# Two early sums beside an item, over fewer items, and longer loop bodies

## The chip, the cores and the metric

The kernel runs on one core of a Trainium2 chip. The metric is the time of one execution in device microseconds (us). Three runs before the change gave a median of 4777.93 us. The core's engines are named as in the profile: PE is TensorE (PEld its weight loads), DVE VectorE, ACT ScalarE, POOL GpSimd, SP SyncE.

## The reference

Two graph layers with a residual and a layer norm each, on 6250 nodes of width 128 and 206,250 edges sorted by destination. The change lies in the second one:

```python
edge_index = jnp.stack([src, dst])
x = _layernorm(x + _L0_gnn_ref(x, src, dst, W, a_left, a_right), axis=-1)
msg = jnp.concatenate([x[col], edge_attr, edge_t], axis=1)      # row, col = src, dst
agg = jax.ops.segment_sum(msg, row, num_segments=x.shape[0])
out = 0.5 * (agg @ Wm + bm) + (x @ Wr + br)
x = _layernorm(x + out, axis=-1)
```

The edges come sorted by destination, but this sum runs over their sources.

## The kernel before, in words

The program has five stages: `setup_stage`, `first_layer_stage` (the first graph layer), `record_stage`, `sum_stage` and `norm_store_stage`. The last but two and the last but one matter here.

Work is cut into items of 512 edges (`IT`), four tiles of 128 edges each. All edges of an item lie in one block of 128 destination nodes. There are K = 453 items; a few of them are short or empty.

**The record stage** makes a record of 129 words for each edge: the edge's share of the second layer (already multiplied by the weights) and the number of its source node. For each item, SyncE loads the edges' numbers, their destinations spread over all partitions, and their features (`load`, lines 805 to 816). It reuses one of six slots (`SLOTS`), so it waits until the records of six items earlier have been scattered (`sp.wait_ge(scattered[s], moved)`). ScalarE and VectorE build one-hot matrices and the places of the records; TensorE ranks the edges by source block (lines 951 to 956) and makes the records (lines 966 and 967); ScalarE copies them out of PSUM (line 887). GpSimd scatters them to a table in memory, one indirect DMA for each of up to four tiles (`scatter`, line 857). The place of a record is sorted by source block: 49 blocks of 128 source nodes.

**A sum** loads 512 consecutive records of one source block, builds a one-hot matrix of the source within the block, multiplies on TensorE (four matmuls of 128x128 in f32) and adds the result to the block's rows of `g.sums`.

The records of the first `TURN` items are kept apart from those of the items after. The sums over the early part need no later record, so they run inside the record stage, one beside each of the items from `FIRST_SUM` on; 246 of them (`KE`). SyncE's part is `load_early` (lines 818 to 824): it reads the start of the sum's records from a table with a register load (`value_load`, line 822), waits until the buffer is free, and issues the DMA. The buffers `sums.rec` have six slots:

```python
e0 = sp.value_load(g.e0t[0:1, EARLY_SRC, bass.ds(m, 1)], min_val=0, max_val=E)
at_least(sp, s_sum, m - SLOTS + 1)
sp.dma_start(sums.rec[:, s, :, :], g.rec_d[bass.ds(e0, IT), :].rearrange("(p j) w -> p j w", p=P)).then_inc(rec_in[s], 16)
```

VectorE's part are lines 1103, 1108 and 1115, ScalarE's lines 918 and 922, TensorE's line 987. All of them are called through `with_sums`, which runs `step` (the item) and `beside` (the sum) one after the other on each engine. The sum of step m is added two steps later (line 1115).

**The late sums**, 303 of them (`KL`), run in `sum_stage`, when no scatter is left: the same work with loads from SyncE and GpSimd in turn. In all 549 sums are done, early and late.

**The order** of the work is written by hand. Each engine has a list of its own, made by the helper `rounds`: a hardware loop (`Fori`) whose body holds two rounds of six items, that is 12 items a turn, and rests written out one after another. On SyncE the items 207 to 221 and 450 to 452 are written out, the items 222 to 449 run in 19 turns of 12.

Of the kernel before, what the change touches and what calls it, by code (L numbers as in the profile page):

```python
# [34 lines left out]
EC = -(-(E + IT) // (P * 16)) * 16  # L35
EP = EC * P
SLOTS = 6
DEPTH = 3


K = -(-(E // IT + NB - DEPTH) // SLOTS) * SLOTS + DEPTH
KC = K + 2 * SLOTS
LAG = 6
CHUNK = EC // 4
TURN = 33 * SLOTS
FIRST_SUM = 34 * SLOTS + DEPTH
KE = TURN + NB - 1
KL = K - TURN + NB - 1
LATE = E + IT
assert EC % 4 == 0 and KE % SLOTS == 0 and KE <= K - FIRST_SUM and KL % SLOTS == DEPTH and FIRST_SUM >= TURN + SLOTS  # L50
DIGIT = 6
PACK = 4
PACKED_ONES = sum(1 << DIGIT * n for n in range(PACK))
REST = 16
OUT = float(1 << KC.bit_length())
WRITTEN = NB // (2 * SLOTS) * 2
assert WRITTEN * SLOTS + DEPTH > NB
# [32 lines left out]
def at_least(eng, s, n):  # L90

    if not isinstance(n, int) or n > 0:
        eng.wait_ge(s, n)
# [7 lines left out]
LOOPS = (K - DEPTH) // SLOTS  # L101


def rounds(eng, n, first, work, begin=0):

    with eng.Fori(begin // 2, n // 2) as pair:
        i = pair * 2
        for c in range(first, first + 2 * SLOTS):
            work(i, c)
    if n % 2:  # L110
        for c in range(first, first + SLOTS):
            work(n - 1, c)


def skewed(eng, step, loops=LOOPS):

    for c in range(DEPTH):
        step(0, c)
    rounds(eng, loops, DEPTH, step)
    for c in range(DEPTH, 2 * DEPTH):  # L120
        step(loops, c)


def ahead(eng, work, loops=LOOPS):

    for c in range(SLOTS):
        work(0, c)
    rounds(eng, loops - 1, SLOTS, work)
    for c in range(SLOTS, SLOTS + DEPTH):
        work(loops - 1, c)  # L130


def item(i, c, count=K):

    return not isinstance(i, int) or 0 <= i * SLOTS + c < count


def setup_stage(nc, g, xt, w, wt, a2, src_h, dst_h):


    with ExitStack() as ctx:
# [177 lines left out]
        def _(dve):  # L319
            chain = [0]  # L320

            def link(ins):

                chain[0] += 1
                ins.then_inc(s_chain, 1)
                dve.wait_ge(s_chain, chain[0])
# [84 lines left out]
            link(nc.vector.tensor_copy(turn[:, :], g.iota[:, 0:KC + 1]))  # L411
            link(nc.vector.tensor_scalar(turn[:, :], turn[:, :], REST.bit_length() - 1, None, ALU.arith_shift_right))
            link(nc.vector.tensor_scalar(rests[:, :], turn[:, :], spare[:, 0:1], None, ALU.min))
            link(nc.vector.tensor_tensor(nth[:, :], rests[:, 1:KC + 1], rests[:, 0:KC], ALU.subtract))
            link(nc.vector.scalar_tensor_tensor(nth[:, :], nth[:, :], OUT, rests[:, 0:KC], ALU.mult, ALU.subtract))
            link(nc.vector.tensor_tensor(nth[:, :], nth[:, :], g.iota[:, 0:KC], ALU.add))
            nc.vector.tensor_scalar(past[:, DST, :], nth[:, 0:KC], col[:, 0:1], None, ALU.is_ge).then_inc(s_col, 1)
            dve.wait_ge(s_it, 1)
            link(nc.vector.scalar_tensor_tensor(e0f[:, DST, :], nth[0:1, 0:KC], float(IT), ps[1][0:1, 0:KC], ALU.mult, ALU.add))
            link(nc.vector.tensor_scalar(ends[:, 0:1], e0f[:, DST, TURN:TURN + 1], float(E), None, ALU.min))  # L420
            nc.vector.tensor_scalar(ends[:, 1:2], ends[:, 0:1], -1.0, float(LATE + E), ALU.mult, ALU.add).then_inc(s_turn, 1)
# [303 lines left out]
def record_stage(nc, g, meta_h, dst_h, feat_h):  # L725


    with ExitStack() as ctx:
# [55 lines left out]
        def with_sums(eng, step, beside):  # L784

            begin = FIRST_SUM - DEPTH
            for k in range(-LAG, WRITTEN * SLOTS + DEPTH):
                step(0, k)
            rounds(eng, begin // SLOTS - 2, DEPTH, step, WRITTEN)
            for k in range(FIRST_SUM - 2 * SLOTS, FIRST_SUM + 2 * SLOTS):  # L790
                step(0, k)
                beside(0, k - FIRST_SUM)

            def both(i, c):
                step(i, c)
                beside(i - begin // SLOTS, c - DEPTH)

            rounds(eng, LOOPS, DEPTH, both, begin // SLOTS + 2)
            for c in range(DEPTH, 2 * DEPTH):
                both(LOOPS, c)  # L800

        @block.sync
        def _(sp):
            def load(i, c):
                s, k = c % SLOTS, i * SLOTS + c
                again = not isinstance(i, int) or c >= SLOTS
                moved = sp.value_load(g.moved[0:1, bass.ds(k - SLOTS, 1)], min_val=16, max_val=16 * CH * KC) if again else None
                e0 = sp.value_load(g.e0t[0:1, DST, bass.ds(k, 1)], min_val=0, max_val=EP - IT)
                if again:
                    sp.wait_ge(s_src, k - SLOTS + 1)  # L810
                    sp.wait_ge(s_rec, k - SLOTS + 1)
                    sp.sem_inc(s_free, 1)
                    sp.wait_ge(scattered[s], moved)
                sp.dma_start(meta[:, s, :, :], meta_h[bass.ds(e0, IT), :].rearrange("(j p) w -> p j w", p=P)).then_inc(edge_in[s], 16)
                sp.dma_start(dsts[:, s, :], dst_h[bass.ds(e0, IT)].unsqueeze(0).to_broadcast([P, IT])).then_inc(edge_in[s], 16)
                sp.dma_start(feat[0:FE, s, :], feat_h[:, bass.ds(e0, IT)]).then_inc(edge_in[s], 16)

            def load_early(i, c):
                if not item(i, c, KE):
                    return  # L820
                s, m = c % SLOTS, i * SLOTS + c
# [4 lines that stand above are left out]
            begin = FIRST_SUM - DEPTH  # L826
            for k in range(SLOTS):
                load(0, k)
            rounds(sp, begin // SLOTS - 2, SLOTS, load)
            for k in range(begin - SLOTS, begin + 3 * SLOTS):  # L830
                load_early(0, k - FIRST_SUM)
                load(0, k)

            def both(i, c):
                load_early(i - begin // SLOTS, c - DEPTH)
                load(i, c)

            rounds(sp, LOOPS - 1, SLOTS, both, begin // SLOTS + 2)
            for c in range(SLOTS, SLOTS + DEPTH):
                both(LOOPS - 1, c)  # L840
            last = [(k % SLOTS, sp.value_load(g.moved[0:1, k:k + 1], min_val=16, max_val=16 * CH * KC)) for k in range(K - SLOTS, K)]
            for s, moved in last:
                sp.wait_ge(scattered[s], moved)
                sp.sem_inc(s_pass, 1)
# [23 lines left out]
        def _(act):  # L868
# [41 lines left out]
            def beside(i, c):  # L910
# [11 lines left out]
                nc.scalar.activation(sums.hot[:, u, 0:EARLY, :], sums.apart[:, c % 2, :, :], ACT.Relu, scale=-1.0, bias=1.0).then_inc(s_hot_a, 1)  # L922

            with_sums(act, step, beside)

        @block.tensor
        def _(pe):
# [45 lines left out]
            def beside(i, c):  # L973
# [14 lines left out]
                mm.then_inc(s_sum, 1)  # L988

            with_sums(pe, step, beside)  # L990

        @block.vector
        def _(dve):

            def step(i, c):
# [22 lines left out]
                if old:  # L1018

                    dve.wait_ge(s_ranked, k)  # L1020
                    at_least(dve, s_base, k - 1)
                    if isinstance(k, int) and k - 1 == TURN:
                        nc.vector.tensor_copy(g.base[:, :], g.base_late[:, :]).then_inc(s_switch, 1)
# [72 lines left out]
            def beside(i, c):  # L1096
# [13 lines left out]
                if b is not None:  # L1110
# [4 lines left out]
                    nc.vector.tensor_tensor(g.sums[:, b, :], g.sums[:, b, :], ps_a[v][:, 0:D].unsqueeze(1), ALU.add).then_inc(s_acc, 1)  # L1115

            with_sums(dve, step, beside)


# [256 lines left out]
```

## Time and profile before

| | |
|---|---|
| median of 3 runs | 4777.93 us (4771.79 to 4778.01) |
| the profiled execution | 4773.54 us, span 4771.9 us |
| busy share of the span | TensorE 70%, VectorE 62%, ScalarE 58%, GpSimd 69% |
| record stage | about 2210 to 4386 us of the span |
| early sums | from 3146 us on, 246 of them |
| late sums | about 4386 to 4738 us, 303 of them |
| scatters (line 857) | 1639, 1628.2 us busy, 993 ns each |

How to read it. The span runs from the first to the last instruction; the profiled execution's own time is a little longer than its span. Busy time of an engine counts its operations, not its register, branch and DMA-issuing instructions. SyncE does nothing but issue, so it has no busy time; its DMA issues stand in the rows in order of time with the time that each took, under the name SPq. What lies between two such rows is register work, checks and waits. "Idle before" in brackets is the time for which the engine had nothing running just before a row, and what ended it; "issue" means that the profile names no cause.

### The profile page before, as it was taken

What the parts mean: (1) busy time and instruction counts of PE and PEld (TensorE: products, weight loads), DVE (VectorE), ACT (ScalarE), POOL (GpSimd) and SP (SyncE); (2) the same over time, 40 slices, a digit from 0 to 9 for tenths busy, and PEclk for the clock granted to TensorE, in tenths of its full rate; (3) what the DMA queues carried; (4) which work ended last, traced back from release to release, by engine and by line L of the source; (5) the groups of instructions that cost most, each with busy time, mean ns of one, the idle gap of its engine ahead of it and who ended that gap; (6) DMA issues with size and microseconds to landing.
All of it is one profiled execution on the core that took longest, in us unless ns stands there. A gap on an engine that the chain in (4) does not pass through costs nothing. (4 is left out here: it accounts for less than half of the span.)

```text
span 4771.9 us, 152390 instructions
## 1 busy us (share of the span) xinstructions
PE 3342.9 (70%) x32248; PEld 3001.4 (63%) x32249; DVE 2973.9 (62%) x15118; ACT 2769.2 (58%) x7055; POOL 3294.5 (69%) x3453
## 2 busy tenths in 40 slices
PE   4667676766666776666876666676677776776996
PEld 3656666655655666565665556566666666666886
DVE  6676666776666666666754444456555555555777
ACT  1666665666555565555644444356555555555898
POOL 1777777777777777775777777777777777776221
PEclk7777767777677666777887888899888899888998
DMA  4322222222222222223565566577888888886776
GB/s 109 58 53 54 54 52 54 54 53 54 54 55 55 54 55 54 54 54 79 141 138 138 135 142 139 133 175 182 184 183 185 182 185 181 184 185 166 230 232 189
DMA packets 771039, 563.33 MB, mean 118 GB/s; under 512 B 555405, under 2 KB 568660, under 8 KB 770448
## 3 DMA queue, kind: packets, MB, share of 16 engines
q1 hardware_dynamic: 653600, 302.72, 32.8%
q0 software_dynamic: 116976, 256.48, 19.1%
q14 instruction: 422, 3.46, 0.2%
q8 instruction: 41, 0.67, 0.1%
HBM read 445.32 MB, written 115.33 MB: 117 GB/s over the span
## 5 line engine op out<-in xcount | busy, mean ns | idle before, releaser
L857 POOL DMA_INDIRECT records<-rec,to x1639 | 1628.2, 993 | 542.2 <-issue 461.7
L544 POOL DMA_INDIRECT rows<-node_table,meta x1639 | 1575.9, 962 | 520.4 <-issue 464.7
L967 PE MATMUL ps_g<-wm,feat 128*128 128x128 f32 x3624 | 931.7, 344 | 0.0
L627 PE MATMUL ps_o<-rows,wgt 128*128 128x130 f32 x3624 | 764.5, 376 | 101.3 <-DVE wgt L718 97.9
L880 ACT ACTIVATE apart<-dsts,nid 128x512 bf16<-128x512 int32 x453 | 326.4, 720 | 800.7 <-DMA feat<-feat_h 800.4
L627 PEld LDWEIGHTS ps_o<-rows,wgt 128*128 128x128 f32 x3624 | 653.9, 270 | 122.1 <-DVE wgt L718 117.0
L609 PE MATMUL ps_x<-identb,rows 128*128 128x128 bf16 x3624 | 387.3, 271 | 487.1 <-DMA rows<-node_table,meta 454.3
L966 PE MATMUL ps_g<-first,hot_t 128*128 x5436 | 694.9, 242 | 0.0
L1015 DVE TENSOR_SCALAR rel<-meta,b 128x4 f32<-128x4 int32 x453 | 122.0, 269 | 898.7 <-DMA feat<-feat_h 831.3
L967 PEld LDWEIGHTS ps_g<-wm,feat 128*128 128x128 f32 x3624 | 660.6, 227 | 0.0
L609 PEld LDWEIGHTS ps_x<-identb,rows 128*128 128x128 bf16 x3624 | 295.3, 123 | 562.8 <-DMA rows<-node_table,meta 519.8
L559 ACT ACTIVATE apart<-iotab,rel 128x128 bf16<-128x128 bf16 x1812 | 576.8, 389 | 69.3 <-DVE rel L651 69.3
L667 DVE CUSTOM_DVE_ANT_0 seen<-ps_x,hot_t 128x512 bf16<-128x512 f32 x453 | 313.2, 691 | 434.9 <-PE ps_x L609 292.7
L951 PE MATMUL ps_p<-of,tri 128*128 128x200 bf16 x453 | 125.0, 276 | 627.6 <-DVE of L1056 623.6
L966 PEld LDWEIGHTS ps_g<-first,hot_t 128*128 128x128 bf16 x5436 | 501.9, 110 | 42.8 <-issue 0.3
L951 PEld LDWEIGHTS ps_p<-of,tri 128*128 128x128 bf16 x453 | 45.1, 100 | 703.4 <-DVE of L1056 610.1
L579 ACT ACTIVATE hot_t<-ps_t 128x512 bf16<-128x512 bf16 x453 | 269.7, 595 | 221.9 <-PE ps_t L600 196.1
L1193 PE MATMUL ps_a<-rec,hot 128*128 128x128 f32 x2424 | 327.8, 290 | 40.2 <-DVE hot L1222 40.0
L574 ACT ACTIVATE sc<-sc 128x4 f32<-128x4 f32 x453 | 93.0, 205 | 435.0 <-DVE sc L686 380.6
L1193 PEld LDWEIGHTS ps_a<-rec,hot 128*128 128x128 f32 x2424 | 298.2, 193 | 69.9 <-DVE hot L1222 32.2
L718 DVE SCALAR_TENSOR_TENSOR wgt<-sc,hot 128x512 f32<-128x512 f32 x453 | 310.7, 686 | 0.0
L883 ACT ACTIVATE hot_t<-apart 128x512 bf16<-128x512 bf16 x453 | 285.2, 630 | 16.7
(227 smaller groups left out, 6627.0 us busy)
## 6 DMA issues: line engine op xcount, KB each, us to landing
dsts<-dst_h SPq DMA_DIRECT2D x453, 256.0 KB
rec3e<-records SPq DMA_DIRECT2D x246, 258.0 KB
feat<-feat_h SPq DMA_DIRECT2D x453, 128.0 KB
rec<-records SPq DMA_DIRECT2D x152, 258.0 KB, 3.1
rec<-records POOLq DMA_DIRECT2D x151, 258.0 KB, 3.0
rows<-node_table,meta POOLq DMA_INDIRECT x1639
records<-rec,to POOLq DMA_INDIRECT x1639
meta<-meta_h SPq DMA_DIRECT2D x907, 4.0 KB
```

The costliest lines, as they stand in the source:

```text
L544: pool.indirect_dma_start(out=rows[:, s, j, :], out_offset=None, in_=g.table_d, in_offset=bass.IndirectOffsetOnAxis(ap=meta[:, s, j, 0:1], ...
L559: apart_j = nc.scalar.activation(apart[:, j, :], g.iotab[:, :], ACT.Abs, bias=rel[:, c % 2, j:j + 1])
L609: mm = nc.tensor.matmul(ps_x[u][:, j * P:(j + 1) * P], parts[:, h:h + 1].to_broadcast([P, P]), g.identb[:, :], start=h == 0, stop=h == 1)
L627: mm = nc.tensor.matmul(ps_o[u][:, 0:SW], wgt[:, u, j, :], rows[:, (c - 2) % SLOTS, j, 0:SW], start=j == 0, stop=j == CH - 1)
L667: nc.vector.tensor_tensor_reduce(seen[:, v, :], ps_x[v][:, :], hot_t[:, v, :], 1.0, 0.0, ALU.mult, ALU.max, mx[:, v, 0:1]).then_inc(s_max, 1)
L718: nc.vector.scalar_tensor_tensor(wgt[:, u, :, :], sc[:, u, 3, :].unsqueeze(2).to_broadcast([P, CH, P]), MOST, hot[:, (c - 2) % DEPTH, :, : ...
L857: pool.indirect_dma_start(out=g.rec_d, out_offset=bass.IndirectOffsetOnAxis(ap=to[:, s, j:j + 1], axis=0), in_=rec[:, s, j, :], in_offset= ...
L880: nc.scalar.activation(apart[:, :], dsts[:, c % SLOTS, :], ACT.Abs, bias=g.nid[:, bass.ds(k, 1)], scale=-1.0).then_inc(s_apart, 1)
L883: nc.scalar.activation(hot_t[:, c % 2, :], apart[:, :], ACT.Relu, scale=-1.0, bias=1.0).then_inc(s_hot_t, 1)
L966: nc.tensor.matmul(to_j, hot_t[:, u, j * P:(j + 1) * P], g.parts[:, bass.ds(b, 1), h, :], start=h == 0, stop=False)
L967: mm = nc.tensor.matmul(to_j, feat[:, s, j * P:(j + 1) * P], g.wm2[:, :], start=False, stop=True)
L1193: mm = nc.tensor.matmul(ps_a[u][:, 0:D], hot[:, u, j, :], rec[:, s, j, 0:D], start=j == EARLY, stop=j == EARLY - 1)
```

## The change

Three things change. `TURN` goes from item 198 to item 276, so more records belong to the early part: 324 early sums and 225 late ones in place of 246 and 303. `FIRST_SUM` goes from item 207 to item 291, and from there on each item has two sums beside it (`EACH`), so the 84 items 207 to 290 have none any more. And in the part with sums the loops have eight rounds in their body, 48 items a turn (`LONG`), on every engine but GpSimd, whose loop has no sums in it. On SyncE the items 291 to 305 and 450 to 452 are written out, and the items 306 to 449 run in three turns.

```diff
-TURN = 33 * SLOTS
-FIRST_SUM = 34 * SLOTS + DEPTH
+TURN = 46 * SLOTS
+EACH = 2
+FIRST_SUM = 48 * SLOTS + DEPTH
...
+LONG = 8
...
-def rounds(eng, n, first, work, begin=0):
-
-    with eng.Fori(begin // 2, n // 2) as pair:
-        i = pair * 2
-        for c in range(first, first + 2 * SLOTS):
+def rounds(eng, n, first, work, begin=0, per=2):
+
+    turns = (n - begin) // per
+    with eng.Fori(0, turns) as turn:
+        i = turn * per + begin if begin else turn * per
+        for c in range(first, first + per * SLOTS):
             work(i, c)
-    if n % 2:
-        for c in range(first, first + SLOTS):
-            work(n - 1, c)
+    for c in range(first, first + (n - begin - turns * per) * SLOTS):
+        work(begin + turns * per, c)
...
-            rounds(eng, begin // SLOTS - 2, DEPTH, step, WRITTEN)
-            for k in range(FIRST_SUM - 2 * SLOTS, FIRST_SUM + 2 * SLOTS):
+            rounds(eng, begin // SLOTS - 4, DEPTH, step, WRITTEN)
+            for k in range(FIRST_SUM - 4 * SLOTS, FIRST_SUM + 2 * SLOTS):
                 step(0, k)
-                beside(0, k - FIRST_SUM)
+                for n in range(EACH):
+                    beside(0, EACH * (k - FIRST_SUM) + n)
 
             def both(i, c):
                 step(i, c)
-                beside(i - begin // SLOTS, c - DEPTH)
-
-            rounds(eng, LOOPS, DEPTH, both, begin // SLOTS + 2)
+                for n in range(EACH):
+                    beside((i - begin // SLOTS) * EACH, EACH * (c - DEPTH) + n)
+
+            rounds(eng, LOOPS, DEPTH, both, begin // SLOTS + 2, 2 if eng is nc.gpsimd else LONG)
...
             def both(i, c):
-                load_early(i - begin // SLOTS, c - DEPTH)
+                for n in range(EACH):
+                    load_early((i - begin // SLOTS) * EACH, EACH * (c - DEPTH) + n)
                 load(i, c)
 
-            rounds(sp, LOOPS - 1, SLOTS, both, begin // SLOTS + 2)
+            rounds(sp, LOOPS - 1, SLOTS, both, begin // SLOTS + 2, LONG)
```

SyncE's list, in its loop with sums, before: the early load of a sum (lines 822 and 824, `e0t` is the table of starts), then the beginning of the item's own load (line 807, `moved` is the count of scatters to wait for).

```order
L822 ISA
L822 TENSOR_LOAD e0t
L822 ISA x2
L93 REGISTER_ALU
L824 ISA [waits se_sum]
L824 DMA rec3e<-records 128x516
L807 ISA
L807 TENSOR_LOAD moved
L807 ISA x2
```

After the change, at the same place; six lines further down in the file, so that line 822 is now 826, 824 is 828 and 807 is 811.

```order
L826 ISA
L826 TENSOR_LOAD e0t
L826 ISA x2
L95 REGISTER_ALU
L828 ISA [waits se_sum]
L828 DMA rec3e<-records 128x516
L826 ISA
L826 TENSOR_LOAD e0t
L826 ISA x2
L95 REGISTER_ALU
L828 ISA [waits se_sum]
L828 DMA rec3e<-records 128x516
```

The six rows of an early load stand there twice, one after the other, and the item's own load comes behind the second one. The body of SyncE's loop goes from row 593 to row 804 of its list before and from row 653 to row 1765 after.

TensorE's list, in its loop with sums, before: the end of an item (line 967) and its sum (line 987).

```order
L967 MATMUL ps_g1<-wm2,feat 128x128
L982 REGISTER_ALU
L987 MATMUL ps_y0<-rec3e,hot3e 128x128 [waits se_acc,se_hot_b]
L987 MATMUL ps_y0<-rec3e,hot3e 128x128
L987 MATMUL ps_y0<-rec3e,hot3e 128x128 [waits se_hot_a]
L987 MATMUL ps_y0<-rec3e,hot3e 128x128
```

After, where line 967 is 973 and line 987 is 993:

```order
L973 MATMUL ps_g1<-wm2,feat 128x128
L988 REGISTER_ALU
L993 MATMUL ps_f0<-rec3e,hot3e 128x128 [waits se_acc,se_hot_b]
L993 MATMUL ps_f0<-rec3e,hot3e 128x128
L993 MATMUL ps_f0<-rec3e,hot3e 128x128 [waits se_hot_a]
L993 MATMUL ps_f0<-rec3e,hot3e 128x128
L988 REGISTER_ALU
L993 MATMUL ps_f1<-rec3e,hot3e 128x128 [waits se_acc,se_hot_b]
L993 MATMUL ps_f1<-rec3e,hot3e 128x128
L993 MATMUL ps_f1<-rec3e,hot3e 128x128 [waits se_hot_a]
L993 MATMUL ps_f1<-rec3e,hot3e 128x128
```

A second sum of four matmuls into another of the three banks stands behind the first one; nothing else on TensorE moved.

## Rows read from the trace of the kernel before

**Rows 1.** Table of stages: us, busy us (instructions) by engine, clock, DMA share, GB/s.

```profile
2400.00:3140.00 740.00, 491.14 (x4611) 437.06 (x4612) 339.92 (x2005) 308.54 (x523) 565.25 (x571) 0.81 0.61 138
3160.00:4355.00 1195.00, 857.98 (x8712) 801.51 (x8712) 696.70 (x3872) 709.96 (x1452) 894.71 (x901) 0.90 0.83 184
4386.00:4732.00 346.00, 321.84 (x2380) 292.77 (x2380) 262.66 (x1193) 308.90 (x895) 81.17 (x151) 0.98 0.74 230
```

**Rows 2.** GpSimd in order of time: start, us, what ran, idle before.

```profile
3588.44 0.98 POOL L857 DMA_INDIRECT records<-rec,to  x1 [2.34 <-DVE rec L1062]
...
4381.85 0.98 POOL L857 DMA_INDIRECT records<-rec,to  x1 [0.30 <-issue]
```

**Rows 3.** SyncE's waits, plain stretch, then with sums: us, times, longest.

```profile
SPq L814 <- DMA records<-rec,to: 211.2, 114, 3.4
...
SPq L814 <- DMA records<-rec,to: 5.1, 5, 1.6
```

**Rows 4.** SyncE in order of time, the middle of a turn.

```profile
3707.66 0.38 SPq L814 DMA_DIRECT2D meta<-meta_h  x1
...
3708.70 0.49 SPq L816 DMA_DIRECT2D feat<-feat_h  x1
3710.14 0.34 SPq L824 DMA_DIRECT2D rec3e<-records  x1
3712.11 0.38 SPq L814 DMA_DIRECT2D meta<-meta_h  x1
```

**Rows 5.** SyncE in order of time, two items across a turn.

```profile
4284.95 0.39 SPq L814 DMA_DIRECT2D meta<-meta_h  x1
...
4294.00 0.39 SPq L814 DMA_DIRECT2D meta<-meta_h  x1
```

**Rows 6.** SyncE in order of time, line 814 at the anchors.

```profile
3147.94 0.38 SPq L814 DMA_DIRECT2D meta<-meta_h  x1
...
3560.85 0.38 SPq L814 DMA_DIRECT2D meta<-meta_h  x1
...
3638.68 0.40 SPq L814 DMA_DIRECT2D meta<-meta_h  x1
...
4348.77 0.38 SPq L814 DMA_DIRECT2D meta<-meta_h  x1
...
4356.77 0.38 SPq L814 DMA_DIRECT2D meta<-meta_h  x1
```

**Rows 7.** SyncE in order of time, written-out items.

```profile
3140.91 0.38 SPq L814 DMA_DIRECT2D meta<-meta_h  x1
...
3143.83 0.38 SPq L814 DMA_DIRECT2D meta<-meta_h  x1
...
3183.55 0.38 SPq L814 DMA_DIRECT2D meta<-meta_h  x1
...
3187.75 0.38 SPq L814 DMA_DIRECT2D meta<-meta_h  x1
...
3191.78 0.38 SPq L814 DMA_DIRECT2D meta<-meta_h  x1
```

**Rows 8.** The records' tile, line 1217: ns, first and last start.

```profile
L1217 DVE TENSOR_SCALAR rel<-rec,b x303: 221/229/319, 4388.9 to 4735.5; 128x4 f32<-128x4 f32 x152
```

**Rows 9.** All engines in order of time, one sum from load to end.

```profile
3705.70 0.34 SPq L824 DMA_DIRECT2D rec3e<-records  x1
...
3713.54 0.23 DVE L1015 TENSOR_SCALAR rel<-meta,b 128x4 f32<-128x4 int32 x1 [2.01 <-DMA feat<-feat_h]
...
3715.43 0.26 PE L951 MATMUL ps_p<-of,tri 128*128 128x200 bf16 x1 [0.99 <-DVE of L1056]
...
3717.60 1.06 PE L987 MATMUL ps_y<-rec3e,hot3e 128*128 128x128 f32 x8
```

**Rows 10.** DMA issues of the plain stretch.

```profile
dsts<-dst_h SPq DMA_DIRECT2D x163, 256.0 KB
```

**Rows 11.** Waits in the stretch with sums: us, times, longest.

```profile
DVE rel L1015 <- issue: 67.1, 19, 5.0
```

More of the change, by code:

```diff
@@ L49 @@
 LATE = E + IT
-assert EC % 4 == 0 and KE % SLOTS == 0 and KE <= K - FIRST_SUM and KL % SLOTS == DEPTH and FIRST_SUM >= TURN + SLOTS
+assert EC % 4 == 0 and KE % SLOTS == 0 and KE <= EACH * (K - FIRST_SUM) and KL % SLOTS == DEPTH and FIRST_SUM >= TURN + SLOTS
 DIGIT = 6
@@ L830, in _ @@
             for k in range(begin - SLOTS, begin + 3 * SLOTS):
-                load_early(0, k - FIRST_SUM)
+                for n in range(EACH):
+                    load_early(0, EACH * (k - FIRST_SUM) + n)
                 load(0, k)
             def both(i, c):
-                load_early(i - begin // SLOTS, c - DEPTH)
+                for n in range(EACH):
+                    load_early((i - begin // SLOTS) * EACH, EACH * (c - DEPTH) + n)
                 load(i, c)
-            rounds(sp, LOOPS - 1, SLOTS, both, begin // SLOTS + 2)
+            rounds(sp, LOOPS - 1, SLOTS, both, begin // SLOTS + 2, LONG)
             for c in range(SLOTS, SLOTS + DEPTH):
```

## The prediction

> **What bounds the kernel now.** I read the page first: TensorE, the busiest engine, is at 70% of the span, so the limit has to be found stage by stage. Then I read a table of stages [rows 1], and for the two engines that could set the pace of the record stage, GpSimd and SyncE, their waits and their rows in order of time. The change touches the second half of the record stage (items with an early sum beside them) and the late sum stage. The table has a stretch of each: a plain stretch of the record stage, the stretch with sums, the late sums.
>
> GpSimd issues the scatters of line 857. The counts in [rows 1] give 740 / 571 = 1.296 us per scatter in the plain stretch and 1195 / 901 = 1.326 us with sums. One scatter and its overhead are 1.29 us from start to start [rows 2], so GpSimd sets the pace of the plain stretch and loses a little over 2% in the other. SyncE is the other side. Before its line 814 it must wait until the scatters of six items earlier have landed. That wait ends a stall 114 times in the plain stretch, for 211.2 us in all, but only 5 times, for 5.1 us, with sums [rows 3]. There SyncE waits for nothing; it is busy issuing. In the middle of a loop turn an item takes it 4.45 us, from one line 814 at 3707.66 to the next at 3712.11 [rows 4], and the same figure comes back item after item. Once in twelve items, where its loop turns, the item takes 4294.00 - 4284.95 = 9.05 us [rows 5], 4.6 more than its 4.45. After such a turn GpSimd runs dry, as at 3588.44 where it sits idle 2.34 us until VectorE's line 1062 [rows 2]. So with sums **SyncE's own instructions set the pace**, at 4.9 us per item, closely followed by GpSimd.
>
> **The change part by part.** The anchors are the starts of line 814 for items 207, 291, 306, 450 and 452 (counted along the line's rows): 3147.94, 3560.85, 3638.68, 4348.77 and 4356.77 us [rows 6].
>
> *Items 207 to 290 lose their sum.* They took 412.9 us. At GpSimd's pace of the plain stretch they take 1.296 / 1.326 of it, 403.5: **-9 us**.
>
> *An added early load on SyncE.* The listing shows that each item gets a second copy of the rows of lines 822 to 824: a register load from memory, its checks, a wait and a DMA. What it costs can be read: line 816 ends at 3708.70 + 0.49 = 3709.19, line 824 starts at 3710.14 and takes 0.34 [rows 4], together 0.95 + 0.34 = 1.29 us. In code written out without a loop, an item without a sum takes 3143.83 - 3140.91 = 2.92 us and two with a sum 3187.75 - 3183.55 = 4.20 and 3191.78 - 3187.75 = 4.03 us [rows 7], so the load adds 1.28 or 1.11; 1.1 us is the lower bound. The upper one is 1.5: the 1.44 from 816 to 824, and a little for the waits of a fuller queue. I take 1.29, since it comes from the same loop code. Nothing hides it: SyncE has no idle time there.
>
> *Items 306 to 449* run in SyncE's loop before and after. They took 710.1 us with 11 turns inside. Without the turns an item takes (710.1 - 11 x 4.6) / 144 = 4.58. After: 144 x (4.58 + 1.29) = 845.3, and three turns of 48 items have two jumps back, 9.2 us, 854.5 in all: **+144 us**. The saving on turns, nine of them or 41 us, is in this figure.
>
> *Items 291 to 305* are written out now. They took 77.8 us, two turns included; 15 items at 4.1 + 1.1 = 5.2, the rates of written-out code [rows 7], take 78: **0**. *Items 450 and 451*: 8.0 us, now 10.4: **+2**.
>
> *The end of the stage.* The last scatter started at 4381.85 [rows 2], 25 us after the last line 814, because GpSimd had a queue of items then. When SyncE is slower than GpSimd by a whole us per item there is none: the data of an item is ready about 13 us after its line 814 (5 us for the transfers, then the work of three engines), and four scatters follow, about 18 us in all: **-7 us**.
>
> *The late stage* loses 78 of its 303 sums. Line 1217 runs 303 times from 4388.9 to 4735.5 [rows 8], 346.6 / 302 = 1.148 us each: **-89.5 us**. Rate and limits of that stage stay, with TensorE and ScalarE both over 85% busy in it [rows 1].
>
> The other engines have room for a second sum at 5.87 us an item. TensorE works on item and sum from 3715.43 to 3718.66 [rows 9], 3.23, and a second sum adds the 1.06 us of line 987: 4.29. The plain stretch has 163 items [rows 10], 740 / 163 = 4.54 us each, and the stretch with sums 242 (its 1452 instructions of ScalarE, six an item), 4.94 each. ScalarE is busy 308.5 / 163 = 1.89 us an item without and 710.0 / 242 = 2.93 with a sum [rows 1], so two make 4.0; VectorE goes from 2.09 to 2.88 and to 3.7. GpSimd needs 901 / 242 x 1.296 = 4.83. Of the transfers' share, 0.61 x 4.54 = 2.8 us and 0.83 x 4.94 = 4.1 us, a load is 1.3: 5.4 of 5.87 is 0.92, high, but within a turn it is 4.1 / 4.58 = 0.90 now.
>
> Sum: -9 + 0 + 144 + 2 - 7 - 89.5 = **+40.5 us**. The profiled execution took 4773.5 us (its span is 4771.9), 4.4 below the median of the runs, so it comes to 4814 and the median to 4777.9 + 40.5 = **4818 us**.
>
> *A rule on the turns.* In the loop with sums VectorE stops too, 19 times for 67.1 us with nothing that the trace names as the cause [rows 11]. The listing gives SyncE 212 rows for a turn with sums (593 to 804) and 140 without. The Trainium skill (Advanced Engine Details and Errata, Sequencer and Instruction Queues) says that an engine's instruction cache holds two lines of 256 instructions, more on TensorE. By that rule a turn of 48 items, 1113 rows, is never held, and if each stretch of code as long as today's turn cost what a turn costs today, the sum would be about +104 us instead of +40.5 (the first rival). The trace speaks against that reading: items written out one after another, which are never held either, run at 4.0 to 4.2 us [rows 7].
>
> **The rivals.**
> *Fetch, slower still.* The stops come with the amount of code and not with the jump. Then 1113 / 212 = 5.25 stops of 4.6 us per turn, 72 us for three turns against the 9 counted: 4818 + 63 = 4881. For it: the stops are there on two engines. Against it: [rows 7].
> *The six buffers of the early records, slower still.* They now hold the sums of three items, not six. SyncE must wait at item k for the first sum of item k - 3. From line 824 of an item at 3705.70 through VectorE's line 1015 at 3713.54 to the end of its sum at 3718.66 are 13.0 us [rows 9]; with the second load ahead of the item's own, 14.3, against 3 x 5.87 = 17.6. It decides if transfers get later by over 3 us, or if TensorE stays at half clock. At 19 us an item takes 6.3: 4818 + 62 = 4880.
> *Faster: SyncE's issuing is hidden.* If most of SyncE's gaps were waits that the trace doesn't name, a second load would fall into them. GpSimd's pace of 4.83 us would hold: items 306 to 449 take 144 x 4.83 = 695.5, -15 in place of +144, and the whole comes to 4818 - 159 = 4659. It decides where a load adds less than 0.3 us. For it: two engines are close to the limit now. Against it: the 1.1 to 1.3 us in code with no loop [rows 7], and a rate that is 4.45 us again and again with no wait in it [rows 3, 4].
> *The change doesn't do what it says*: the listing shows both loads and both sums in every item, so this has no chance of its own.
>
> **How the numbers follow.** The forecast has 0.77. Its own range comes from the cost of a load: at 1.1 us it is 4818 - 27 = 4791, at 1.5 it is 4848; the smaller terms (start, end, turns) may add 15 us on either side, 4776 to 4863. The fetch rival has 0.07, the buffers 0.08, the faster case 0.08. The range of 4772 to 4876 takes in the forecast and part of the two slower rivals, and leaves out the faster case. A change of 0.2%, 9.6 us, is about what can be told from none. Faster by more than that: the faster case and 0.03 of the forecast, 0.11. Within it: 0.08 of the forecast, a load that costs 0.95 to 1.08 us, or the like from the smaller terms. Slower: 0.66 of the forecast and both slower rivals, 0.81. Gain and loss meet where a load costs 1.01 us (144 x 0.28 = 40.5).
>
> **What would show it.** Right: line 814 comes every 5.8 to 5.95 us from item 306 on, with two starts of line 824 some 1.3 us apart, SyncE shows no wait, GpSimd waits about 1 us per item on average, and the late stage is 258 us long. Wrong: items at 4.9 us (SyncE was not the limit), waits of SyncE for TensorE's sums (the buffers), or gaps of 4 us inside a turn (fetch). A late stage that loses less than 80 us would break the gain side.

## The result, and the profile after

The changed kernel took a median of 4831.99 us (4827.3 to 4835.82, four runs) against 4776.93 us of the kernel before (4771.79 to 4778.01, four runs): the ratio is 1.0117 with the interval 1.0099 to 1.0134, 55.1 us slower. The forecast was 4818 us, slower, with SyncE's own instructions as the cause. In the changed program the lines of this part stand a few lines lower: 814 is now 818, 815 and 816 are 819 and 820, 824 is 828, 857 is 863, 1015 is 1021, 1062 is 1068, 1217 is 1223.

The profiled execution took 4835.82 us with a span of 4834.0 us. The first view is its table of stages, with the columns of [rows 1]: the plain stretch, the stretch with two sums an item, the late sums.

```profile
2400.00:3140.00 740.00, 480.39 (x4609) 428.06 (x4606) 340.88 (x2020) 309.87 (x530) 565.81 (x569) 0.83 0.61 138
3570.00:4500.00 930.00, 704.78 (x6887) 665.50 (x6888) 587.49 (x3132) 626.60 (x1411) 582.86 (x589) 0.92 0.81 199
4537.00:4780.00 243.00, 224.94 (x1668) 205.47 (x1668) 185.22 (x836) 216.37 (x627) 56.05 (x105) 0.99 0.74 229
```

The plain stretch is as it was. In the second one GpSimd starts a scatter every 930 / 589 = 1.58 us, where it started one every 1.326 with one sum and 1.296 with none. No engine is near full there: TensorE, the busiest, is busy for 76% of the stretch after 72% before, and the transfers' share is 0.81 after 0.83. Something that the busy columns don't show sets the pace.

SyncE in order of time, line 818 at the five anchors of [rows 6]:

```profile
3154.72 0.38 SPq L818 DMA_DIRECT2D meta<-meta_h  x1
...
3555.67 0.38 SPq L818 DMA_DIRECT2D meta<-meta_h  x1
...
3639.87 0.38 SPq L818 DMA_DIRECT2D meta<-meta_h  x1
...
4501.77 0.39 SPq L818 DMA_DIRECT2D meta<-meta_h  x1
...
4512.29 0.39 SPq L818 DMA_DIRECT2D meta<-meta_h  x1
```

Items 306 to 449 took 4501.77 - 3639.87 = 861.9 us, where they had taken 710.1. The records' tile, line 1223, as in [rows 8]:

```profile
L1223 DVE TENSOR_SCALAR rel<-rec,b x225: 221/229/333, 4537.3 to 4795.2; 128x4 f32<-128x4 f32 x113
```

The 225 late sums take 257.9 us after 346.6, so the late stage gave back what it was to give. The loss lies in SyncE's loop. Two items of it in order of time, from the middle of a turn, as in [rows 4] (x2 is two loads in one row):

```profile
3651.64 0.39 SPq L818 DMA_DIRECT2D meta<-meta_h  x1
3652.22 0.36 SPq L819 DMA_DIRECT2D dsts<-dst_h  x1
3652.68 0.51 SPq L820 DMA_DIRECT2D feat<-feat_h  x1
3654.12 1.58 SPq L828 DMA_DIRECT2D rec3e<-records  x2
3657.36 0.38 SPq L818 DMA_DIRECT2D meta<-meta_h  x1
...
3723.57 1.68 SPq L819 DMA_DIRECT2D dsts<-dst_h  x1
...
3918.25 0.38 SPq L818 DMA_DIRECT2D meta<-meta_h  x1
...
3928.26 0.39 SPq L818 DMA_DIRECT2D meta<-meta_h  x1
```

The item takes 5.72 us, where one with a single load took 4.45. The pair of loads lasts 1.58 us and one issue 0.34, so the second starts 1.24 us after the first. The fourth place is an item of the same loop body in which the issue of line 819 takes 1.68 us in place of 0.36. The last two rows are an item across the loop's jump: 10.01 us.

The waits between 3560 and 4500 us, SyncE's own and then two of other engines (us in total, times, longest):

```profile
SPq L828 <- PE ps_f L993: 4.4, 6, 1.4
SPq L818 <- DMA records<-rec,to: 1.5, 1, 1.5
```

```profile
DVE rel L1021 <- DMA feat<-feat_h: 276.6, 147, 4.5
...
POOL records L863 <- issue: 222.3, 511, 6.9
POOL records L863 <- DVE rec L1068: 126.4, 82, 6.1
```

SyncE waited 5.9 us in all. The engines behind it wait for the data that it asks for: VectorE for the feature transfer in 147 items, GpSimd for VectorE's records. A scatter on GpSimd that follows another at once has 0.30 us ahead of it; taking 0.30 from each of the 511 leaves 69 us, and with the 126.4 GpSimd waits 195 us over the stretch's 158 items, 1.2 us an item. So the profile has a loop that is always issuing and a chain of engines that always waits for it.

### The profile page after: what moved, and what is told of

Read it like the earlier page. It is cut to its first block and busy times, and to the rows that moved or that the text cites. A ratio compares the mean times of both kernels' runs of the same rounds, so it can differ in the third digit from the quotient of the medians.

```text
span 4834.0 us, 151909 instructions
## 1 busy us (share of the span) xinstructions
PE 3403.1 (70%) x32248; PEld 3062.6 (63%) x32249; DVE 2975.0 (62%) x15118; ACT 2766.9 (57%) x7055; POOL 3275.5 (68%) x3414
## 3 DMA queue, kind: packets, MB, share of 16 engines
q0 software_dynamic: 113856, 246.18, 17.9%
## 5 line engine op out<-in xcount | busy, mean ns | idle before, releaser
L973 PE MATMUL ps_g<-wm,feat 128*128 128x128 f32 x3624 | 958.3, 353 | 0.0
L629 PE MATMUL ps_o<-rows,wgt 128*128 128x130 f32 x3624 | 782.6, 382 | 94.0 <-DVE wgt L720 88.8
L629 PEld LDWEIGHTS ps_o<-rows,wgt 128*128 128x128 f32 x3624 | 671.1, 276 | 114.4 <-DVE wgt L720 107.7
L611 PE MATMUL ps_x<-identb,rows 128*128 128x128 bf16 x3624 | 400.1, 277 | 472.9 <-DMA rows<-node_table,meta 449.1
L972 PE MATMUL ps_g<-first,hot_t 128*128 x5436 | 713.8, 246 | 0.5 <-issue 0.5
L973 PEld LDWEIGHTS ps_g<-wm,feat 128*128 128x128 f32 x3624 | 682.3, 234 | 0.0
L611 PEld LDWEIGHTS ps_x<-identb,rows 128*128 128x128 bf16 x3624 | 306.0, 126 | 548.6 <-DMA rows<-node_table,meta 515.0
L972 PEld LDWEIGHTS ps_g<-first,hot_t 128*128 128x128 bf16 x5436 | 515.1, 112 | 49.0 <-issue 1.9
L566 ACT ACTIVATE hot<-apart 128x512 bf16<-128x512 bf16 x453 | 285.2, 629 | 14.3
L893 ACT ACTIVATE rec<-ps_g 128x512 f32<-128x512 f32 x453 | 263.3, 581 | 31.2 <-PE ps_g L973 30.7
```

What stands on the lines that cost most here:

```text
L566: nc.scalar.activation(hot[:, c % DEPTH, :, :], apart[:, :, :], ACT.Relu, scale=-1.0, bias=1.0).then_inc(s_hot, 1)
L611: mm = nc.tensor.matmul(ps_x[u][:, j * P:(j + 1) * P], parts[:, h:h + 1].to_broadcast([P, P]), g.identb[:, :], start=h == 0, stop=h == 1)
L629: mm = nc.tensor.matmul(ps_o[u][:, 0:SW], wgt[:, u, j, :], rows[:, (c - 2) % SLOTS, j, 0:SW], start=j == 0, stop=j == CH - 1)
L972: nc.tensor.matmul(to_j, hot_t[:, u, j * P:(j + 1) * P], g.parts[:, bass.ds(b, 1), h, :], start=h == 0, stop=False)
L973: mm = nc.tensor.matmul(to_j, feat[:, s, j * P:(j + 1) * P], g.wm2[:, :], start=False, stop=True)
```

## The experiments

Three theories were to be told apart: SyncE's own instructions set the pace of the part with two sums; the second load's transfer, or TensorE and the buffers behind it, do; or the length of the code does. Each ratio below is against the kernel before, run on the same chip beside it.

**Long bodies alone.** The kernel after with one sum an item, in the places of the kernel before, and turns of 48 items kept.

```diff
-TURN = 46 * SLOTS
-EACH = 2
-FIRST_SUM = 48 * SLOTS + DEPTH
+TURN = 33 * SLOTS
+EACH = 1
+FIRST_SUM = 34 * SLOTS + DEPTH
```

> The kernel before with the bodies of 48 items alone: one early sum beside each of the items 207 to 452, 303 late sums. Theory A (SyncE's own instructions set the pace of the stretch with sums; without its turns an item takes it 4.58 us, less than GpSimd's 4.83): GpSimd sets the pace then, about 30 us fewer than before, some 4747 us (4735 to 4760). If a long body costs fetches all along it: 4777 or more.

Measured: 4753.88 us, ratio 0.9945 (0.9924 to 0.9966). The half of the change that lengthens the loops is a gain by itself, of 0.55%, so the loss belongs to the other half, two sums beside each of fewer items. SyncE's waits between 3560 and 4350 us in this kernel:

```profile
SPq L818 <- DMA records<-rec,to: 37.3, 30, 2.9
```

With three jumps back in place of 18 SyncE has time left again and waits for scatters 30 times, where it did 5 times before [rows 3]. An item takes 4.83 us on average, which is the pace worked out for GpSimd, and GpSimd stands idle for 187 us in all ahead of its 610 scatters in this stretch, hardly more than the 0.30 us that each has at the least. So SyncE was the limit by little, and GpSimd is next.

**No range checks on SyncE.** In the kernel after, the starts of the item's transfers and of the early loads are read without the two check instructions each that follow a register load; the early loads otherwise stay.

```diff
+            def held(at, least, most):
+                return nc.s_assert_within(sp.value_load(at), least, most, skip_runtime_bounds_check_because="...")
...
-                e0 = sp.value_load(g.e0t[0:1, DST, bass.ds(k, 1)], min_val=0, max_val=EP - IT)
+                e0 = held(g.e0t[0:1, DST, bass.ds(k, 1)], 0, EP - IT)
...
-                e0 = sp.value_load(g.e0t[0:1, EARLY_SRC, bass.ds(m, 1)], min_val=0, max_val=E)
+                e0 = held(g.e0t[0:1, EARLY_SRC, bass.ds(m, 1)], 0, E)
```

> The changed kernel; on SyncE in the record stage the range checks behind each register load of a start (six of about 28 instructions per item with two sums) are left out, all loads and DMAs stay. Theory A: a check costs 0.1 to 0.15 us, so an item takes 5.0 to 5.3 us instead of 5.92, 4832 less 100 to 140: 4690 to 4735. If transfers, TensorE or the buffers set the pace: 4832, within 10 us.

Measured: 4735.1 us, ratio 0.9929 (0.9903 to 0.9955), at the upper edge of what was expected. Six instructions an item that touch no data and start no transfer turn a loss of 1.17% into a gain of 0.71%. SyncE in order of time, and its longest wait between 3560 and 4400 us (three lines further down here: 821 is 818, 831 is 828):

```profile
3700.23 1.33 SPq L831 DMA_DIRECT2D rec3e<-records  x2
3702.94 0.38 SPq L821 DMA_DIRECT2D meta<-meta_h  x1
...
3708.27 0.39 SPq L821 DMA_DIRECT2D meta<-meta_h  x1
```

```profile
SPq L831 <- PE ps_f L996: 15.1, 11, 3.9
```

The pair of loads lasts 1.33 us, 0.99 from start to start, and the median item takes 5.14 us after 5.75: 0.1 us for each check. Waits for sums appear now, small ones. A little of the gain is lost at the jumps: the two items across them take 12.33 and 13.16 us here, 4.4 us more than in the kernel after.

**The kernel before without its checks.** The same edit in the kernel before.

> The kernel before with SyncE's range checks of the starts in the record stage left out, nothing else. Theory A: SyncE needs 4.58 less about 0.45 us for an item with one sum, under GpSimd's 4.83, so that its turns are caught up and GpSimd sets the pace: 25 to 35 us fewer than before, about 4745 to 4752. If checks matter only in long bodies or with two sums: 4775, within 8 us.

Measured: 4742.93 us, ratio 0.994 (0.9921 to 0.9959). SyncE's waits between 3160 and 4330 us:

```profile
SPq L817 <- DMA records<-rec,to: 192.9, 121, 3.7
```

Those of the kernel before were 5.1 us. SyncE is relieved and an item takes 4.82 us on average, GpSimd's pace once more. So in the kernel before SyncE was the limit with one sum already, and relieving it was worth 0.6% without any second sum.

The edit relieves SyncE in a second way here: the stop at the loop's jump is gone. A turn of 12 items has 259 instructions of SyncE in this trace, where it had 307 in the kernel before. SyncE's rows at one jump, first in the kernel before, then here (ns, first and last start in us):

```profile
L106 SPq COMPARE_BRANCH  x1: 58/58/58, 4286.7 to 4286.7; - x1
L106 SPq FUSED_REGOPS  x1: 83/83/83, 4291.0 to 4291.0; - x1
```

```profile
L106 SPq COMPARE_BRANCH  x1: 45/45/45, 4256.7 to 4256.7; - x1
L106 SPq FUSED_REGOPS  x1: 83/83/83, 4257.0 to 4257.0; - x1
```

From the end of the branch to SyncE's next instruction 3.5 to 4.9 us pass at the eleven jumps between items 306 and 449 of the kernel before, and 0.26 us at each of the eleven here. In every one of those eleven stops an instruction packet of 8 KB starts on queue 14, and SyncE goes on 1.5 to 1.7 us after its start. In these items that queue brings 116 packets in the kernel before and 58 here. The plain stretch of the kernel before, with 211 instructions a turn, has 0.25 us at its jumps too. So the stop is a wait for code, as far as the trace can show it, and the 0.6% is the worth of the checks and of the stops together.

**A small second transfer.** In the kernel after, the second early load of an item in the loops moves one tile of four; the sum then adds up stale rows.

```diff
-                sp.dma_start(sums.rec[:, s, :, :], g.rec_d[bass.ds(e0, IT), :].rearrange(...)).then_inc(rec_in[s], 16)
+                tiles = 1 if not isinstance(i, int) and c % EACH else CH
+                sp.dma_start(sums.rec[:, s, 0:tiles, :], g.rec_d[bass.ds(e0, IT), :].rearrange(...)[:, 0:tiles, :]).then_inc(rec_in[s], 16)
```

> The changed kernel; in the loops the second early load of an item moves one tile of four (64.5 KB instead of 258), so that the sum there uses older records in three tiles; SyncE's instructions are the same. Theory A: 4832, within 8 us. If the transfers set the pace: the item's share of them falls from about 4.8 to 3.9 us, and the time by up to 0.9 x 144 = 130 us, to GpSimd's pace: 4700 to 4750.

Measured: 4829.41 us, ratio 1.011 (1.0093 to 1.0127), no change from the kernel after. Its table of stages between 3570 and 4500 us, as for the kernel after:

```profile
3570.00:4500.00 930.00, 694.41 (x6869) 655.52 (x6867) 584.61 (x3129) 625.09 (x1406) 581.97 (x589) 0.93 0.70 168
```

The transfers' share went from 0.81 to 0.70, and GpSimd still issued 589 scatters in these 930 us. The transfers are not the limit.

**Half a second sum.** In the kernel after, the second sum of an item has two of its four matmuls.

```diff
-                for j in (*range(EARLY, CH), *range(EARLY)):
+                tiles = (EARLY, 0) if c % EACH else (*range(EARLY, CH), *range(EARLY))
+                for j in tiles:
```

> The changed kernel; the second sum of an item has two of its four matmuls on TensorE, the other two are left out. Theory A: 4832, within 8 us. If TensorE, or the wait of SyncE for buffers that TensorE frees, sets the pace: 0.5 us per item less, 4750 to 4760.

Measured: 4825.88 us, ratio 1.0105 (1.0088 to 1.0122). Between 3570 and 4500 us TensorE was busy for 664.09 us after 704.78, although at a granted clock of 0.88 after 0.92, and GpSimd issued 591 scatters after 589. TensorE's share and the time at which a buffer comes free make no difference that the intervals can tell. Nor does TensorE's clock set the pace: it was lower here, and the kernel no slower.

**Short turns.** The kernel after with turns of 12 items, so that nine jumps come back and the work stays.

```diff
-LONG = 8
+LONG = 2
```

> The changed kernel with bodies of 12 items in place of 48: twelve turns on SyncE instead of three for items 306 to 449. Theory A (SyncE sets the pace, so that every stop of SyncE at a turn is paid in full): nine more jumps at 4.6 to 5 us, 4832 + 41 to 45: about 4874. If the stops of SyncE are hidden behind another engine: 4832, within 8 us.

Measured: 4866.95 us, ratio 1.0197 (1.0181 to 1.0213). Items 306 to 449 took 900.5 us, 38.6 more than with turns of 48. SyncE at a jump:

```profile
3699.34 0.38 SPq L818 DMA_DIRECT2D meta<-meta_h  x1
3699.92 0.36 SPq L819 DMA_DIRECT2D dsts<-dst_h  x1
3700.37 0.57 SPq L820 DMA_DIRECT2D feat<-feat_h  x1
3707.65 1.58 SPq L828 DMA_DIRECT2D rec3e<-records  x2
3710.92 0.39 SPq L818 DMA_DIRECT2D meta<-meta_h  x1
```

Ahead of the loads 3707.65 - 3700.94 = 6.71 us pass, 0.93 in the middle of a turn. The eleven items across a jump take 11.31 us on average, 5.5 more than the median of 5.77. With them set aside an item takes (900.5 - 11 x 5.54) / 144 = 5.83 us, against 5.92 in long bodies. So the stops come with the jumps, and long code that runs straight costs about 0.09 us an item, not a stop of 4.6 us for each length of a former turn.

**The second loads on ScalarE's queue, one item ahead.** If SyncE is the limit, two sums should pay where another engine issues half of the early loads. This kernel has no checks on SyncE either; ScalarE issues the odd loads while it works on the sum two loads earlier.

```diff
-                for n in range(EACH):
-                    load_early((i - begin // SLOTS) * EACH, EACH * (c - DEPTH) + n)
+                load_early((i - begin // SLOTS) * EACH, EACH * (c - DEPTH))
...
+                c += EACH
+                if c % EACH and item(i, c, KE):
+                    s, m = c % SLOTS, i * SLOTS + c
+                    e0 = nc.s_assert_within(act.value_load(g.e0t[0:1, EARLY_SRC, bass.ds(m, 1)]), 0, E, ...)
+                    at_least(act, s_sum, m - SLOTS + 1)
+                    act.dma_start(sums.rec[:, s, :, :], g.rec_d[bass.ds(e0, IT), :].rearrange(...)).then_inc(rec_in[s], 16)
```

> The changed kernel without SyncE's range checks of the starts (as in e5) and with the second early load of each item issued from ScalarE's queue, one item ahead. Theory A: SyncE needs about 4.3 us per item then, so GpSimd's 4.85 is the pace if ScalarE (4.0 us busy and about 1 us of issuing) keeps up: 4832 less 1.0 x 147, about 4680 (4670 to 4710). If the loads' transfers set the pace: about 4735, as e5.

Measured: 4806.48 us, ratio 1.0069 (1.0055 to 1.0083). That is 126 us over what was expected. The waits between 3570 and 4400 us name what took SyncE's place (line 1117 is 1109 of the kernel after, 831 is 828, 1001 is 993):

```profile
DVE rel3e L1117 <- DMA rec3e<-records: 227.9, 135, 4.0
```

```profile
SPq L831 <- PE ps_f L1001: 165.4, 82, 9.5
SPq L831 <- PE ps_y L1001: 79.8, 39, 5.5
```

VectorE waits for the early records, 228 us, a wait that does not stand in the kernel after's list; and SyncE, which has time now, waits 245 us for the sums that run late with them. The load left too late: one item ahead is about 5 us.

**The same, two items ahead.**

```diff
-                c += EACH
+                c += 2 * EACH
...
-                for n in range(EACH if k == FIRST_SUM else 1):
+                for n in range(EACH if FIRST_SUM <= k < FIRST_SUM + 2 else 1):
```

> As e9, but ScalarE issues the second early load two items ahead instead of one. In e9 VectorE waited 227.9 us in 830 for these records and SyncE 245 us for TensorE's sums. If the lead of one item was what held e9: the waits of VectorE mostly go, an item takes 5.0 to 5.2 us instead of 5.8, 4806 less 90 to 120: 4690 to 4720. If ScalarE's own issuing (its queue stands while it loads a start and issues) is the limit: 4790 to 4810, as e9.

Measured: 4677.05 us, ratio 0.9815 (0.9789 to 0.9841), better than expected and faster than both kernels. Its table of stages between 3570 and 4300 us, and SyncE's longest wait there:

```profile
3570.00:4300.00 730.00, 619.79 (x6408) 578.03 (x6409) 547.54 (x2914) 567.40 (x1312) 541.27 (x546) 0.98 0.94 236
```

```profile
SPq L831 <- PE ps_f L1001: 79.8, 82, 4.7
```

GpSimd starts a scatter every 730 / 546 = 1.34 us, with two sums beside each item. Items 306 to 449 take 720.3 us after 861.9, and the late stage still has 78 sums fewer. VectorE's wait for the early records is gone from the list. What limits this kernel was not taken apart: GpSimd's pace, the transfers at a share of 0.94 and the two jumps, whose items take 13.17 and 15.13 us, all stand close to one another.

## Why the prediction was right or wrong

Its sum was made of six terms, and the two profiles give each of them.

| term | predicted, us | measured, us |
|---|---|---|
| items 207 to 290 lose their sum | -9 | 400.95 - 412.91 = -12.0 |
| items 291 to 305, written out | 0 | 84.2 - 77.8 = +6.4 |
| items 306 to 449 | +144 | 861.9 - 710.1 = +151.8 |
| items 450 and 451 | +2 | 10.5 - 8.0 = +2.5 |
| last load to last scatter | -7 | 17.9 - 25.1 = -7.2 |
| late stage | -89.5 | 257.9 - 346.6 = -88.7 |
| sum | +40.5 | +52.8 |

The medians differ by 55.1 us, so the terms hold nearly all of it. The two profiled executions differ by 62.3; 6.8 of that is there before item 207, which starts anywhere from 3143.0 to 3154.7 us over the profiles of this study.

**The limit** was named rightly, and the experiments show it rather than only fit it: taking six checks an item off SyncE gains about 95 us on the kernel after, while cutting the second transfer to a quarter, or the second sum to half, gains nothing that the intervals can tell. The weaker form of the same statement, that SyncE led GpSimd by little in the kernel before, is shown by the long bodies alone and by the kernel before without its checks, both of which fall back to GpSimd's 4.8 us an item.

**The added load** was priced at 1.29 us and measured 1.24 from start to start; the median item went from 4.52 to 5.75, 1.23 more.

**What was mis-sized in the large term.** The two turns cost 4.3 and 5.3 us over the median item of 5.75, about what was taken for them. The rest of the 8 us is in the body: 18 of the 144 items hold an issue of line 819 or 820 that takes 0.9 to 2.1 us in place of 0.4, as the one of 1.68 us above; together that is about 17 us, 0.12 an item. In the kernel before no item of these has one, and with turns of 12 items one has. They go with the long straight body, then. Without them an item there would have averaged 5.80, under the 5.87 of the prediction, so that two errors partly cancel. They take back part of what the nine missing turns save: nine stops of 5.5 us are 50, of which 38.6 are left by the experiment, where the prediction had 41.

The DMA view of items 306 to 449 counts the packets that bring instructions, here on queue 8 (packets, MB, share), in the kernel after and then in the kernel before:

```profile
q8 instruction: 61, 1.00, 0.5%
```

```profile
q8 instruction: 1, 0.02, 0.0%
```

Each of the 18 long issues overlaps one of these packets of 16 KB in time; the one of 1.68 us starts at 3723.57 and its packet at 3723.55. So they come with the fetch of code; why a packet holds up an issue, and for which engine it is, no run shows. The Trainium skill (Runtime: NRT & Kernel Launch, Instruction fetch mechanics) describes the fetch as a queue of blocks of 256 instructions, the next being brought while the current one runs; the trace agrees in so far as straight code runs on at nearly full rate, and stops of a turn's size come at jumps only, with an instruction packet in each of the eleven that were looked at above.

**The step that failed** is "Items 291 to 305: 0". It took 15 items at 4.1 + 1.1 = 5.2 us, the rates of written-out code. The second load was right there: the pair lasts 1.43 us in a clean item, 1.09 from start to start, and such items take 5.14 to 5.16. But only five of the 15 are clean; the others hold stops of 0.1 to 1.7 us, three of them being 6.6 to 6.8 us long, and the mean is 5.61. The prediction took its rate from a few undisturbed rows [rows 7] where a mean over the stretch was wanted. The trace of the kernel before had one: its written-out items 207 to 221 took 72.0 us, 4.80 each, and 4.41 without the 5.8 us that SyncE waited for scatters. With 4.41 + 1.1 the term would have been +5.

**The rivals.** *Fetch* falls as a large effect: inside a turn no item exceeds its neighbours by more than 1.6 us, where that theory had stops of 4.6 five times a turn, and what it has right is the 17 us above. *The six buffers* fall: SyncE waited 4.4 us for sums, six times, and half a second sum changed nothing. *SyncE's issuing is hidden* falls by the 1.24 us that each load added in full. Its consequence came true by another way, though: where ScalarE issues the second load and the checks are gone, items 306 to 449 run at 5.0 us with two sums and the whole takes 4677 us, near that rival's 4659.

**What would show it.** Line 818 comes every 5.92 us on average outside the turns and every 5.99 with them, a little over the 5.8 to 5.95 that was named, SyncE waits 5.9 us in 940, GpSimd 1.2 us an item (about 1), and the late stage is 257.9 us long (258).

**Where the gain went.** Moving 78 sums out of the late stage returned 88.7 us, as it should. The engines that do the sums had room for them. It was lost on the engine that only asks for their data, at 1.24 us for each of 144 items, since that engine had none left. The Trainium skill (Trainium Kernel Development and Optimization, Key Constraints) says that transfers started from several engines interleave on the same 16 DMA engines, so that spreading them saves issue time alone. The last experiment agrees as to the issue time, and shows a case in which that is the whole point: it was the limit, and moving half of the early loads, with the checks gone, turned 1.17% of loss into 1.85% of gain. The checks' removal alone had given 0.71% of gain.

## What to carry to other kernels

An engine that only issues transfers is not counted as busy, so it is found as the limit in another way: it has no waits, its issues come at an even pace, and the others wait for its data. Before work is moved to a stage with idle engines, price every instruction that the mover adds on the issuing engine, register loads and checks too, and see whether that engine still waits for anything there. If it doesn't, take the checks off it or issue from another queue, and issue early enough: one item ahead was too late here, two were enough. Look at the jump of its loop too: 48 instructions fewer in a turn made a stop of about 4 us vanish.

## What the runs showed of the hardware

- A range check after a register load costs SyncE about 0.1 us: six fewer took an item from 5.75 to 5.14 us. A load whose address comes from a register load takes 1.24 us from start to start with its two checks and 0.99 without, of which the issue itself is 0.34. The rows of line 826 in the kernel after (ns: least, median, most) are:

```profile
L826 SPq FUSED_REGOPS  x612: 46/152/159, 3552.3 to 4510.2; - x153
L826 SPq TENSOR_LOAD <-e0t x324: 262/272/507, 3551.8 to 4509.8; - x162
L826 SPq SEQ_ASSERT  x324: 18/18/24, 3552.5 to 4510.4; - x162
```

  The two checks are the longer of the two FUSED_REGOPS of each load, about 0.15 us, and the SEQ_ASSERT behind it. The register load itself, from a table in SBUF, takes 0.27 us. The Trainium skill (DMA: Bandwidth & Descriptors, Latency and other measured facts) puts the floor of a `tensor_load` at about 600 ns; the trace differs from that, with a least value of 262 ns, and the trace decides here.
- A jump back in SyncE's loop took 0.25 us with 211 instructions a turn and 0.26 with 259. From 307 on it was a stop: 3.5 to 4.9 us in the kernel before (307), 3.0 to 3.7 with short turns and two loads (404), 3.2 and 3.4 in the kernel after (1592), 3.9 and 4.1 without checks (1304), 3.8 and 5.5 in the fastest kernel (1016). No run says why it differs among the long ones.
- The whole item across a jump exceeds the median item by more than that stop: by 4.5 us in the kernel before, 4.3 and 5.3 in the kernel after, 5.5 with short turns and two loads, 7.2 and 8.0 without checks, 8.4 and 10.4 where ScalarE issues as well. No run says why it grew.
- A DMA share of 0.94 at 236 GB/s was reached in the fastest kernel with two sums beside an item, while the kernel after ran slower at 0.81 and 199 GB/s.
